# A two-layer graph network on one core: edge table from bf16 digits, reordered hand-over between the layers, and four runs of filler products

## What was changed

In the opening stage the one-hot `pick` and the values become bf16, with the source index cut into two digits (divided by 128, and the rest) and the destination column moved by 256, so that three small integers stand where two float32 values stood; VectorE puts them together again in `table`. The low parts of the first weights are made after the table instead of before it, the second set in pieces between the steps on the gathered rows, and `hot_q` two hidden steps earlier. Between the layers one of the three tail tiles is normed by VectorE, the stores of the normed tail wait for all three, the memory clearing of GpSimd waits for an earlier event, some loads change places, and tiles lie at other addresses so that they can. In layer 1 each add of the own rows is interleaved with the low parts of the chunk before, and the first product of a block waits for each chunk instead of for all four. At four places TensorE runs 8, 8, 11 and 7 products whose results nothing reads.

```diff
     NB = -(-N // BN)
+    FILL = (8, 8, 11, 7)
     LAST = N - (NB - 1) * BN
...
             sb("relation_0_w1", [128, KC, D], F32, at)
-            pairs = sb("pairs", [EP, 2, W, EJ], F32, at)
+            digits = sb("digits", [EP, 3, W, EJ], BF16, at)
             hot = sb("hot", [EP, W, EJ], BF16, at)
             more_slots = sb("more_slots", [128, 2, W], I32, at)
-            empty = sb("empty", [128, W], F32, at)
+            empty, base = sb("empty", [128, W], F32, at), sb("base", [128, W], F32, at)
             iota_s = sb("iota_s", [EP, SLOTS], F32, at)
...
+        def low_chunks(dve, i, start, stop):
+            _, whole, hi, lo = weights[i]
+            dve.wait_ge(w_high, i + 1)
+            for k in range(start, stop):
+                step = dve.tensor_tensor(lo[:, k, :], whole[:, k, :], hi[:, k, :].bitcast(F32), ALU.subtract)
+            if stop == KC:
+                step.then_inc(w_low, 1)
+
...
             with ExitStack() as at:
-                pick = sb("pick", [EP, EJ, 2, SLOTS], F32, at)
+                pick = sb("pick", [EP, EJ, 2, SLOTS], BF16, at)
             with ExitStack() as at:
...
                     load1(0, 0)
+                    sp.wait_ge(outs.ready, J * NB + len(TAIL))
                     for j, k in enumerate(TAIL):
-                        sp.wait_ge(outs.ready, J * NB + j + 1)
                         sp.dma_start(tail_rows(normed, j), h[0:k, j, :]).then_inc(normed_out, 16)
...
                         sp.dma_start(tail_rows(mid, j), res[0:k, j, :]).then_inc(stored, 16)
-                    store_turned(NB - 1, turned_last)
-                    sp.wait_ge(fused_up, KC)
-                    for i in range(2, RES):
-                        load1(i, i)
                     sp.wait_ge(added1, KC)
                     load_turned1(2, 0)
+                    sp.wait_ge(fused_up, KC)
+                    load1(2, 2)
+                    store_turned(NB - 1, turned_last)
+                    for i in range(3, RES):
+                        load1(i, i)
...
-                    pool.wait_ge(c_done, J * (STEPS * NB + 2))
+                    pool.wait_ge(z_done, STEPS * NB)
                     for tile in (*rows1, more1.rows):
...
                             act.wait_ge(t_done, 2 * NB)
-                            outs.relu_on_scalar(act, b, h, res, range(len(TAIL)))
+                            outs.relu_on_scalar(act, b, h, res, (0, 2))
                         if more_blocks:
...
                         hidden(b, 7)
+                        if head:
+                            one_hot(hot_q, iota_q, NB * J, qidx).then_inc(hots_ready, 1)
                         if more_blocks:
...
                             transposed(b + 1, 0)
-                            if head:
-                                one_hot(hot_q, iota_q, NB * J, qidx).then_inc(hots_ready, 1)
-                            else:
+                            if not head:
                                 dve.wait_ge(turned_out, 16 * Q * b)
...
                         dve.wait_ge(turned_in1[place % 2], 16 * (TURN // 2 * turn + place // 2 + 1))
-                        for c in range(KC):
+
+                        def add_own(c):
                             if c < KC - 1:
...
+
+                        add_own(0)
                         for c in range(KC):
+                            if c < KC - 1:
+                                add_own(c + 1)
                             dve.wait_ge(u_high, KC * b + c + 1)
...
                         step(dve.tensor_scalar(empty[:, :], p_slots[:, 0:W], 0.0, ABSENT, ALU.is_equal, ALU.mult))
-                        step(dve.scalar_tensor_tensor(to_src, p_slots[:, 0:W], -1.0, empty[:, :], ALU.add, ALU.add))
-                        return dve.tensor_scalar(to_col, p_slots[:, W:2 * W], -1.0, None, ALU.add)
+                        step(dve.scalar_tensor_tensor(base[:, :], p_slots[:, 0:W], 128.0, empty[:, :], ALU.mult, ALU.add))
+                        step(dve.scalar_tensor_tensor(to_src, p_slots[:, W:2 * W], -128.0, base[:, :], ALU.add, ALU.add))
+                        return dve.scalar_tensor_tensor(to_col, p_slots[:, 2 * W:3 * W], BN / 2, empty[:, :], ALU.add, ALU.add)
...
                     fma(prt, qidx, -float(P), dstf)
+                    floor_div(src_hi, rank, srcf, 128, 127 / 2)
+                    fma(src_lo, src_hi, -128.0, srcf)
                     dve.wait_ge(x_in, 16)
...
                     link(dve.tensor_reduce(rank[:, :], ranks[:, :, :].rearrange("p w i -> p i w"), AX.X, ALU.add))
-                    for i, value in enumerate((srcf, col)):
+                    for i, (value, plus) in enumerate(((src_hi, 1.0), (src_lo, 0.0), (col, -BN / 2))):
                         link(dve.scalar_tensor_tensor(
-                            pairs[:, i, :, :], value[:, :].unsqueeze(1).to_broadcast([EP, W, EJ]), 1.0,
-                            hot[:, :, :], ALU.add, ALU.mult))
+                            digits[:, i, :, :], value[:, :].unsqueeze(1).to_broadcast([EP, W, EJ]),
+                            plus, hot[:, :, :], ALU.add, ALU.mult))
                     choose()
...
                     dve.tensor_copy(rounds_sb[:, :], top[:, 1:2]).then_inc(rounds_ready, 1)
-                    low_part(dve, 0)
                     table(1, slots, link).then_inc(slots_ready, 1)
                     dve.sem_inc(evacuated, 1)
+                    low_part(dve, 0)
                     transposed(0, 0)
...
                     dve.sem_inc(tables_done, 1)
-                    low_part(dve, 1)
+                    low_chunks(dve, 1, 0, 1)
                     stats(0)
+                    low_chunks(dve, 1, 1, 3)
                     rows.split_on_vector(dve, 0)
+                    low_chunks(dve, 1, 3, KC)
                     summed(0, 0, 0)
...
                     body(NB - 1, False)
+                    dve.wait_ge(outs.norm_ready, NB)
+                    dve.tensor_scalar(h[:, 1, :], res[:, 1, :], outs.scale[:, 1:2], outs.shift[:, 1:2], ALU.mult, ALU.add)\
+                        .then_inc(last_scaled, 1)
+                    dve.wait_ge(last_scaled, 1)
+                    dve.tensor_scalar(h[:, 1, :], h[:, 1, :], 0.0, None, ALU.max).then_inc(outs.ready, 1)
                     for m in range(KC):
...
                 def _(pe):
+                    def fill(n, bank, left, right):
+                        for _ in range(n):
+                            pe.matmul(bank[:, :], left, right, start=True, stop=True)
+
...
                             first(b, s, cols=LAST)
+                        fill(FILL[1], sum_bank[0], w2_hi[:, 0, 0:128], w2_hi[:, 0, :])
                         pe.wait_ge(hid_ready, STEPS * (b + 1) + 2)
...
                         for k in range(KC):
+                            if j == 0:
+                                pe.wait_ge(u_ready, KC * b + k + 1)
                             mm = split_product(pe, out_bank[j][:, :],
...
                     def body1(b, turn, i, left):
-                        pe.wait_ge(u_ready, KC * (b + 1))
                         multiply(b, i, 0)
...
                                 pe.wait_ge(picked, PICKS * n + PICKS * i // EJ + 1)
-                            mm = pe.matmul(p_slots[:, 0:2 * W], pick[:, i, :, :].rearrange("p a s -> p (a s)"),
-                                           pairs[:, :, :, i].rearrange("p a w -> p (a w)"),
+                            mm = pe.matmul(p_slots, pick[:, i, :, :].rearrange("p a s -> p (a s)"),
+                                           digits[:, :, :, i].rearrange("p a w -> p (a w)"),
                                            start=(i == 0), stop=(i == EJ - 1))
...
+                    pe.wait_ge(w_high, 1)
+                    pe.wait_ge(evacuated, 1)
+                    fill(FILL[0], out_bank[0], ws_hi[:, 0, 0:128], ws_hi[:, 0, :])
                     pe.wait_ge(w_low, 1)
...
                     pe.wait_ge(evacuated, J * NB + len(TAIL))
+                    fill(FILL[2], out_bank[0], gt_hi[:, 0, 0:128], dense_hi[:, 0, :])
                     aggregate1(0, 0, 0)
+                    pe.wait_ge(evacuated1, 1)
+                    fill(FILL[3], out_bank[0], ws_hi[:, 0, 0:128], ws_hi[:, 0, :])
                     turns(pe, body1)
...
```

More of the change, by code:

```diff
@@ L110, in tiles_of @@
                 return [sb(f"rows1_{i}_{n}", [128, k], dt, layer1) for i in range(TILES + 1)]
+            xr1 = tiles_of("xr", D, F32R)
+            sb("relation_1_rest1", [128, D], F32, layer1)
+            turned1 = [sb("turned1_0", [128, KC, BN], F32, layer1)]
             x1 = tiles_of("x", D, F32)
-            sb("relation_1_rest1", [128, D], F32, layer1)
-            turned1 = [sb(f"turned1_{i}", [128, KC, BN], F32, layer1) for i in range(2)]
-            tiles1 = list(zip(x1, tiles_of("xr", D, F32R), tiles_of("select", BN, F32R)))
             index1 = [sb(f"index1_{i}", [128, 1], I32, layer1) for i in range(TILES)]
+            sb("line_rest1", [128, 80], F32, layer1)
```

(16 more changed lines are left out.)

## The program it belongs to

```python
def layernorm(x): return (x - mean(x)) / sqrt(var(x) + 1e-5)

h = maximum(layernorm(x), 0)                       # layer 0
out = h @ W_self + b_self
for r in range(3):
    agg = segment_sum(h[src] * (edge_type == r), dst, n_nodes)
    z = maximum((h + agg) @ W1[r] + b1[r], 0) @ W2[r] + b2[r]
    out = out + z
x = x + out

h = maximum(layernorm(x), 0)                       # layer 1, edges plus self loops
deg = segment_sum(ones, dst) ; dinv = rsqrt(deg)
agg = segment_sum((h @ W_gcn)[src] * (dinv[src] * dinv[dst]), dst) + b_gcn
x = x + agg @ W_dense + b_dense
```

## The kernel as it stood

| what | value |
|---|---|
| time, median of 3 | 1910.02 us (1907.01 to 1910.07) |
| profiled execution | time 1908.85 us, span 1907.4 us |
| TensorE (PE) busy | 1872.8 us, 98% of the span |
| VectorE (DVE) busy | 1457.7 us, 76% |
| ScalarE (ACT) busy | 793.4 us, 42% |
| GpSimd (POOL) busy | 383.5 us, 20% |
| share of TensorE in the chain that ended last | 92% |
| mean granted TensorE clock | 0.995 of full speed |

### Its profile

One profiled execution on the slowest core, in us unless ns is written; L12 is line 12 of the kernel. 1 busy time (PEld: TensorE's weight loads), 2 busy tenths in 40 slices (PEclk: granted clock), 3 DMA queues, 4 the chain that ended last, 5 costly groups with the idle time before them and its releaser, 6 DMA issues.

```text
span 1907.4 us, 26764 instructions
## 1 busy us (share of the span) xinstructions
PE 1872.8 (98%) x8276; PEld 1542.2 (81%) x8276; DVE 1457.7 (76%) x2932; ACT 793.4 (42%) x1348; POOL 383.5 (20%) x429
## 2 busy tenths in 40 slices
PE   7999999999999999999999999999999999899999
PEld 5778888888888888888888888888888887688887
DVE  7777787877868778687786777867778685788886
ACT  4525353353543534434344353453534544332322
POOL 1121120211202112021120211212212121322320
PEclk9999999999999999999999999999999999899999
DMA  5301230312303213032130321303213034777775
GB/s 184 120 26 52 74 106 19 113 64 61 113 13 114 74 52 117 8 114 73 53 117 8 115 74 51 117 8 117 81 48 103 20 105 155 243 270 269 267 276 185
DMA packets 130659, 199.36 MB, mean 105 GB/s; under 512 B 8859, under 2 KB 49835, under 8 KB 130256
## 3 DMA queue, kind: packets, MB, share of 16 engines
q1 hardware_dynamic: 120870, 177.45, 27.9%
q0 software_dynamic: 9600, 20.51, 3.4%
q10 hardware_dynamic: 42, 0.02, 0.0%
HBM read 125.45 MB, written 83.46 MB: 110 GB/s over the span
## 4 chain that ended last, share of the span: by engine, by line
PE 92%; DVE 5%; ACT 1%; issue 1%; DMA 0%; SPq 0%; DVEq 0%; POOL 0%; POOLq 0%; ACTq 0%
PE out_bank L283 18%; PE out_bank L284 18%; PE out_bank L285 18%; PE hid_bank L283 11%; PE hid_bank L285 10%; PE hid_bank L284 10%; PE sum_bank L1240 3%; PE sum_bank L1375 1%; PE hid_bank L1375 1%; DVE ht L920 1%; PE out_bank L1404 1%; DVE hid_lo L958 0%; ACT hid_bank L761 0%; DMA h<-in_x 0%; DVE sum_bank L945 0%
## 5 line engine op out<-in xcount | busy, mean ns | idle before, releaser
L283 PE MATMUL hid_bank<-g_hi,w_hi 128*128 128x512 f32 (+1 forms) x960 | 368.9, 384 | 1.4 <-DVE g_lo L950 0.7
L283 PE MATMUL out_bank<-w_hi,hid_hi 128*128 128x512 f32 x936 | 366.3, 391 | 3.6 <-DVE hid_lo L958 3.3
L284 PE MATMUL hid_bank<-g_lo,w_hi 128*128 128x512 f32 (+1 forms) x960 | 368.7, 384 | 0.0
L285 PE MATMUL hid_bank<-g_hi,w_lo 128*128 128x512 f32 (+1 forms) x960 | 368.6, 384 | 0.0
L285 PE MATMUL out_bank<-w_hi,hid_lo 128*128 128x512 f32 x936 | 364.8, 390 | 0.0
L284 PE MATMUL out_bank<-w_lo,hid_hi 128*128 128x512 f32 x936 | 364.8, 390 | 0.0
L958 DVE TENSOR_TENSOR hid_lo<-hid_bank,hid_hi 128x512 fp32r<-128x512 f32 x236 | 161.8, 686 | 206.7 <-ACT hid_hi L765 165.0
L761 ACT ACTIVATE hid_bank<-hid_bank,b_col 128x512 f32<-128x512 f32 x240 | 157.0, 654 | 204.9 <-PE hid_bank L285 204.4
L755 ACT ACTIVATE g_hi<-sum_bank 128x512 fp32r<-128x512 f32 x240 | 141.4, 599 | 229.4 <-DVE sum_bank L945 229.4
L920 DVE STREAM_TRANSPOSE ht<-h 32x512 f32<-32x512 f32 x304 | 213.4, 702 | 4.5
L283 PEld LDWEIGHTS out_bank<-w_hi,hid_hi 128*128 128x128 f32 x936 | 176.1, 188 | 44.7 <-DVE hid_lo L958 6.6
(11 more groups left out here) (201 smaller groups left out, 2587.6 us busy)
## 6 DMA issues: line engine op xcount, KB each, us to landing
turned<-turned SPq DMA_DIRECT2D x20, 1024.0 KB, 8.9
h<-in_x SPq DMA_DIRECT2D x19, 1024.0 KB, 5.2
res<-in_x SPq DMA_DIRECT2D x19, 1024.0 KB, 5.2
normed<-hn SPq DMA_DIRECT2D x19, 1024.0 KB, 4.3
mid<-res SPq DMA_DIRECT2D x19, 1024.0 KB, 4.4
turned<-turned SPq DMA_DIRECT2D x76, 256.0 KB, 3.9
res<-mid SPq DMA_DIRECT2D x19, 1024.0 KB, 5.6
out<-res SPq DMA_DIRECT2D x19, 1024.0 KB, 12.2
```

The costliest lines, as they stand in the source:

```text
L283: pe.matmul(bank, s_hi, m_hi, start=start, stop=False)
L284: pe.matmul(bank, s_hi, m_lo, start=False, stop=False)
L285: return pe.matmul(bank, s_lo, m_hi, start=False, stop=stop)
```

## On the chip

New time over old: 0.9953, so close to no change.

The changed kernel took 1900.99 us (median of 6 runs, 1898.71 to 1902.43) against 1909.39 us before (median of 6 runs on the same chip, 1907.01 to 1910.74): a ratio of 0.9953, 95% interval 0.9942 to 0.9965, or 8.4 us less. The profiled execution of the changed kernel took 1902.43 us, the slowest of the six; its span is 1900.9 us, 6.5 us less than the span before, so the pair of traces shows less than the medians.

A forecast was written before the change was run, and what follows sets the result against it. TensorE, busy for 98% of the span, was taken as the bound, with time to gain only in its waits and slow stretches: opening 6.7 us plus hand-over 4.2 us, 10.9 us off 1910.0, gives 1899 us, range 1892 to 1906.

The forecast's parts named there:

- The opening would give 6.7 us: Opening: 4 us from an earlier gather, 1.7 us from a kept clock and 1 us from the hot_q wait, 6.7 us together.
- The table product ends near 27 us: Opening: twenty bf16 products of 180 columns take under 2 us, so the table product ends near 27 us instead of 33.
- The first gather and all that hangs on it come 4 us earlier: Opening: with the first weight's low part moved behind the table, the gather and its dependents come about 4 us earlier.
- The filler keeps the clock behind the gather: Opening, products behind the gather: 3.5 us at a granted clock of 0.51; if filler keeps the clock, 1.7 us comes back.
- The wait for hot_q may give 1 us: Opening: TensorE's 2.7 us wait for hot_q may give 1 us, since VectorE only does the work earlier.
- The hand-over would give 4.2 us: Between the layers: about 0.5 us from the norm, 1.7 us from filler and 2 us from the first product, 4.2 us together.
- 1.7 us for the filler: Hand-over: filler gives back about 1.7 us in the aggregates behind the wait for the gathered rows.
- 2 us for the start on the first chunk: Hand-over: starting at the first chunk shrinks the 4.6 us wait; worth up to 4 us, taken as 2 for next-block rows.
- 0.5 us for the shared norm: Hand-over: the 3.3 us wait for the gathered rows stays, less about 0.5 us for the shared norm.
- The way to the other side: Earlier TensorE meets busy transfers, gains become waits, and 34 filler products stand on the path: 1917 us; chance of slower 0.03.
- only waits and slow stretches can give time: Whole kernel: TensorE is busy for 98% of the span, so only stretches where it waits or runs at 1.2 GHz count.
- the steady blocks keep their time: Steady blocks: they keep their order and their time, so no gain is counted there.

## Review

### Why the prediction came out in time, and where its steps failed

The prediction was 1899 us, 10.9 us less, from 6.7 us in the opening and 4.2 us at the hand-over between the layers. The time was 1900.99, 8.4 us less. The direction and these two places were right. That the forecast gain was only 2.5 us too large is in part luck: the opening gave 4 us less than forecast and the hand-over 1 us less, and a gain that was left out, 1.8 us in the tail of the last block, made up for a part.

**Main cause.** The change gains in three places. At the hand-over about 3 us: before the change TensorE waited 4.6 us for the split first block of layer 1 and then ran that block's first product at half the clock. Now the product starts at the first chunk, and filler (products whose results nothing reads) keeps the clock. With all filler taken out, the wait for all chunks put back and all else as changed, the kernel took 1904.04 us, and the stretch from the fused weights to the third block's aggregates 30.72 us, against 27.76 changed and 30.93 before. For this stretch either one alone is enough: with only the filler taken out the kernel took 1900.28 us (28.05), with only the wait for all chunks put back 1902.37 us (27.93). The two are one gain, not two, and beside the early start the filler earned nothing that the times show. In the opening about 2.7 us: with the opening of before and the rest changed, the kernel took 1903.72 us; how much of it is the clock differs from trace to trace (below). In the tail of the last block 1.8 us, in the pair of traces: before, the products behind a wait of 2.1 us ran at a granted clock of 0.50 to 0.59 for 3.5 us; now they run at full clock, though the filler is not shown to be the reason.

**The opening would give 6.7 us: failed, it gave 2.7.** Three steps of that term missed, and a fourth came near.

- *The table product ends near 27 us.* It ended at 31.6. The cost was taken from columns alone, under 0.1 us a product, while each of the 20 products took 0.32 us, at full clock and at half. The full clock was taken for granted, too: 512 columns in 0.44 us at a clock of 0.51 give an estimate of 0.155 us for 180 columns, 3.1 us for all twenty in place of the forecast 2, and the clock was at half from 26.5 us on. The rest is the step of the operand: neighbouring values of the moving operand lay 40 bytes apart. With the digits stored edge by edge a product took 0.16 us, at half clock. The Trainium skill, "Advanced Engine Details and Errata", section "SBUF Cachelines", says that accesses that each fall on another 16-byte line are slower; the trace agrees for a moving operand of TensorE, by these 0.32 and 0.16 us. Turning the layout alone doesn't pay: that kernel took 1910.38 us, since VectorE then writes with a step and takes 5.5 us a digit in place of 1.41.
- *The first gather and all that hangs on it come 4 us earlier.* It was issued 1.4 us earlier (33.93 against 35.34), and the first aggregates came 0.3 us earlier (0.1 to 1.1 us in five traces with the new opening). GpSimd's gather instruction took 2.32 us in place of 1.26: the low part of the first weight, put behind the table, is one VectorE operation of 2.29 us that was running when the gather began, and the gather ended 1.06 us after it. Cut into four pieces it left the gather 1.32 us. The Trainium skill, "SBUF — State Buffer", section "SBUF: two separate sides", says that a VectorE operation with two inputs in SBUF and a GpSimd operation that reads SBUF lock each other out of a shared port pair for a whole instruction; the trace agrees for the gather, which came second, by these 2.32 and 1.32 us.
- *The filler keeps the clock behind the gather.* In the changed kernel's trace it didn't: the granted clock there was 0.52. The eight products stand ahead of the first block's products, not in the wait for the rows. The first products were fast, TensorE then waited 1.87 us, and the slow stretch came where there is no slack. In three other kernels with the same eight products the clock stayed at 1.00 behind waits of 1.31 to 1.90 us. In the two kernels without any filler the first products were slow, there was no wait, and the clock behind was full. So the clock behind the gather came out either way with the filler, and full in the new opening without it.
- *The wait for hot_q may give 1 us.* This came near. The wait of 2.7 us went, and VectorE, with the same work in another place, now lets TensorE wait 2.0 us for a low part: 0.7 us net.

How much of the opening's gain a trace shows hangs on where the clock falls. In the changed kernel it fell behind this wait of 2.0 us, too (0.52 for 3.5 us); in the kernel without filler, behind the same wait of 2.04 us, it did not. By the first aggregates behind the product that counts the degrees (at 120.23 us before, where the clock had fallen at both places), five kernels with the new opening stood 1.0 to 4.7 us ahead: 1.0 where the clock fell behind the gather and behind this wait, 2.3 where it fell behind this wait alone, 3.8, 4.3 and 4.7 where it fell at neither. What decides whether it falls stays open.

**The hand-over would give 4.2 us: near, with terms that don't add.** The prediction counted 1.7 us for the filler, 2 us for the start on the first chunk and 0.5 us for the shared norm. The stretch gave 3.2 us. The first two each recover the same 3 us: with the filler taken out the first aggregates of layer 1 ran at half the clock again, but this cost 0.3 us by the third block, as TensorE would have waited behind them. The norm gave nothing, and the rows came no sooner (3.28 us after the fused weights, against 3.26 before): all three tiles were normed by 1615.84, but the three stores are issued only from then on, and the first gather began 5.4 us after the scale and shift were ready, against 4.9 us before. All else that changed there (the order of loads, the earlier clearing, the norm) gave 0.2 us together (30.72 against 30.93).

**What was left out: the tail.** The prediction counts no gain for the filler in the last block, and the trace has 1.8 us there. How often it is needed stays open: with the same wait of 2.1 us and no filler there, the clock stayed full in two variants of the changed kernel. There is one trace of before, so 1.8 us is what this trace shows and not an average.

**The way to the other side** was that an earlier TensorE meets busy transfers and that filler stands on the path. The transfers were busy (a DMA share of 0.95 to 1.06 from 1628 to 1656 us), but TensorE lost at most 0.6 us at a time to the rows of layer 1, and from the aggregates of the third block to the end both kernels take 252 us. The filler ended 0.2 to 0.7 us ahead of the data at three of its places; at the fourth the first product of layer 1 followed it at once.

The steps that held: that only waits and slow stretches can give time (TensorE's busy time, with 8.7 us of filler in it, moved by 1.1 us of 1873), and that the steady blocks keep their time (0.4 us less in the pair of traces).

### What to carry to other kernels

A wait of the bottleneck engine at a seam is paid twice if the clock falls in it. Here, starting on the first part that is ready shortened the wait (2.0 us in three pieces without filler, in place of 4.6), and unread products in it kept the clock; each alone gave the gain of both, so count such remedies once and keep the one that is simpler. Filler showed its worth only in that last wait, ahead of work that has no slack. Ahead of the first products, which have slack behind them, it moved the slow stretch to a worse place in one trace of four, and no time shows a gain from it there. A narrower type shortened the product only as far as its operand was laid out for it: read the distance of two products from the trace before counting columns.

### What I had not expected of the hardware

The same wait of TensorE did not do the same in each kernel. Behind 2.1 us in the last block the granted clock fell to 0.50 in the kernel before and stayed at 1.00 in two kernels without filler; behind the same wait of 2.0 us in the opening it fell in two kernels and stayed in four. What makes the difference is not shown. One fall cost 1.6 us in the tail (20.96 us from the products behind the wait to the end of the fused weights, against 19.33 us without filler and without a fall), and the six times of the changed kernel spread over 3.7 us.
